# Two programs behind one branch: the odd cores' program is put first, the steps get new places, and each head says which engine subtracts its maximum

## The edit

It does four things. The condition of the branch is turned round, so that LATE lies directly behind it and EARLY behind the jump. The load of x (512 KB) is issued behind the two small loads that the embedding needs. Which engine subtracts a head's maximum is read from a list for each plan: in LATE 47 of 112 subtractions lie on VectorE, where the rule before put 32; in EARLY 41 of 96, where it put 28. Both tables of slot numbers are new; a few of their lines are shown.

```diff
-VECTOR_FIRST, VECTOR_SHARE = 2, 1
...
 LATE_TIMES = {
...
-    "scores": [154, 266, 390, 497, 605, 710, 811, 924, 1032, 1127, 1294, 1500, 1605, 1731, 1847, 1982, 2079, 2230, 2373, 2511, 2594, 2661, 2738, 2808,
-               2887, 2939, 2994, 3049],
+    "scores": [154, 265, 390, 494, 599, 707, 835, 940, 1073, 1195, 1302, 1435, 1545, 1671, 1829, 1966, 2063, 2130, 2257, 2362, 2486, 2549, 2644, 2718,
+               2836, 2889, 2943, 2993],
...
-    "store": [3573],
+    "store": [3520],
...
+    "shifts_by_vector": [0, 3, 4, 5, 15, 16, 18, 19, 20, 24, 26, 28, 29, 30, 32, 35, 36, 37, 40, 42, 48, 52, 58, 63, 66, 68, 69, 71, 73, 74, 76, 77, 78, 79, 83, 87, 91, 92, 96, 98, 104, 105, 106, 107, 108, 109, 111],
 }
...
     def __init__(self, part):
+        self.vector_shifts = set(part.times["shifts_by_vector"])
...
         for name, slots in part.times.items():
+            if name == "shifts_by_vector":
+                continue
             for i, slot in enumerate(slots):
...
     def by_vector(self, n):
 
-        return n % 4 >= G - (VECTOR_FIRST if n < H else VECTOR_SHARE)
+        return n in self.vector_shifts
...
         def branch(eng, part, program):
 
-            with eng.If(part < 1):
+            with eng.If(part > 0):
+                program(plans[1])
+            with eng.Else():
                 program(plans[0])
-            with eng.Else():
-                program(plans[1])
...
-            sp.dma_start(res[:, :, :], x_dram).then_inc(x_in, 16)
             sp.dma_start(step_i[:, :], a["step"].to_broadcast([P, 1])).then_inc(step_in, 16)
             sp.dma_start(freq_sides[:, :], shape_dram).then_inc(step_in, 16)
+            sp.dma_start(res[:, :, :], x_dram).then_inc(x_in, 16)
```

More of the change, by code:

```diff
@@ L83 @@
     "project_v0": [159, 234],
-    "keep_v0": [203, 276],
+    "keep_v0": [198, 276],
     "condition_rows": [292],
@@ L88 @@
     "modulate": [369, 425, 481],
[L89 to L99, removed]
@@ L100 @@
-    "add_max": [124, 141, 158, 183, 230, 247, 264, 289, 393, 415, 432, 457, 501, 522, 539, 565, 609, 630, 647, 664, 713, 734, 751, 768, 862, 884, 901,
[4 rows of a table removed]
-    "from_max": [141, 158, 195, 216, 250, 265, 301, 312, 414, 438, 449, 474, 521, 546, 556, 582, 629, 653, 678, 681, 736, 760, 780, 785, 880, 904,
[4 rows of a table removed]
-    "turn": [194, 225, 269, 283, 327, 358, 389, 402, 429, 462, 496, 510, 536, 570, 604, 617, 644, 677, 711, 725, 751, 775, 824, 855, 908, 935, 964,
[3 rows of a table removed]
-    "exponent": [207, 239, 283, 296, 340, 371, 402, 427, 451, 476, 510, 534, 559, 583, 617, 642, 666, 696, 725, 749, 793, 807, 838, 869, 923, 948,
[4 rows of a table removed]
@@ L119 @@
[L119 to L141, removed]
@@ L142 @@
-    "store": [2822, 3172, 3387],
-    "ready_gelu": [2895],
-    "hold_warm": [2939, 2970, 3002, 3015, 3098],
+    "add_mask": [38, 63, 89, 115, 140, 166, 191, 217, 243, 268, 294, 319, 345, 401, 457, 513, 539, 564, 590, 615, 641, 667, 692, 718, 743, 778, 818,
+                 844, 870, 895, 921, 946, 972, 998, 1023, 1049, 1074, 1100, 1126, 1151, 1185, 1225, 1251, 1276, 1302, 1328, 1353, 1379],
+    "scores": [97, 203, 336, 439, 564, 663, 783, 908, 1036, 1147, 1278, 1388, 1525, 1603, 1739, 1851, 1919, 1990, 2086, 2180, 2354, 2457, 2566, 2677],
@@ new lines @@
+    "values": [367, 470, 533, 616, 742, 859, 994, 1179, 1337, 1422, 1561, 1668, 1771, 1863, 1933, 1983, 2122, 2194, 2308, 2377, 2524, 2714, 2788, 2856],
+    "keep_context": [396, 499, 560, 642, 768, 886, 1021, 1205, 1371, 1449, 1587, 1694, 1782, 1873, 1944, 1995, 2138, 2210, 2325, 2393, 2575, 2737,
+                     2810, 2881],
+    "turn_context": [411, 514, 586, 650, 776, 956, 1034, 1215, 1385, 1458, 1600, 1707, 1789, 1897, 1957, 2021, 2151, 2232, 2352, 2419, 2584, 2762,
+                     2836, 2889],
@@ new lines @@
+    "divide": [429, 521, 603, 658, 793, 971, 1041, 1231, 1410, 1513, 1621, 1714, 1812, 1913, 1968, 2034, 2158, 2265, 2363, 2426, 2609, 2769, 2843,
+               2896],
+    "add_max": [124, 141, 158, 183, 230, 247, 264, 289, 363, 380, 397, 417, 466, 482, 499, 539, 591, 612, 629, 646, 690, 707, 724, 766, 810, 826, 847,
[4 rows of a table added]
+    "from_max": [141, 158, 175, 200, 250, 264, 281, 306, 383, 409, 438, 441, 486, 512, 517, 556, 614, 629, 648, 667, 716, 740, 778, 789, 839, 859,
[4 rows of a table added]
+    "turn": [194, 225, 269, 283, 327, 358, 389, 402, 416, 430, 461, 492, 505, 523, 555, 589, 638, 652, 691, 704, 731, 764, 810, 823, 850, 881, 930,
[3 rows of a table added]
@@ new lines @@
+    "exponent": [213, 239, 293, 319, 340, 372, 402, 416, 430, 454, 474, 505, 530, 543, 569, 602, 661, 674, 704, 728, 753, 777, 826, 839, 864, 895,
[4 rows of a table added]
+    "load_tile": [207, 239, 283, 296, 340, 372, 402, 416, 430, 443, 474, 505, 519, 536, 569, 602, 651, 666, 704, 718, 745, 777, 823, 837],
+    "turn_channels": [686, 1264, 1732, 2050, 2446, 2909],
+    "keep_channels": [695, 1283, 1741, 2062, 2460, 2924],
+    "output": [713, 1358, 1751, 2210, 2548, 2944],
+    "add_output": [736, 1381, 1782, 2236, 2570, 2967],
@@ new lines @@
+    "inv_std": [768, 1413, 1814, 2268, 2602, 2999, 1175, 1762, 2208],
+    "normalise": [786, 1431, 1828, 2281, 2618, 3011, 1187, 1776, 2224],
+    "after_norm": [802, 1441, 1838, 2290, 2627, 3020],
+    "turn_rows": [805, 1444, 1912, 2372, 2702, 3077, 1201, 1792, 2245],
+    "keep_rows": [815, 1454, 1922, 2382, 2716, 3087, 1211, 1802, 2255],
+    "inner": [832, 890, 939, 968, 1472, 1498, 1543, 1583, 1939, 1961, 2004, 2028, 2395, 2421, 2476, 2500, 2737, 2764, 2812, 2839, 3100, 3122, 3144,
+              3167],
@@ new lines @@
+    "outer": [1016, 1068, 1094, 1121, 1621, 1648, 1690, 1712, 2069, 2100, 2134, 2158, 2586, 2610, 2636, 2660, 2927, 2962, 3023, 3045, 3217, 3239,
+              3261, 3283],
+    "add_inner_bias": [912, 992, 1522, 1605, 1984, 2050, 2444, 2522, 2786, 2861, 3144, 3189],
+    "activate": [927, 1010, 1541, 1620, 2001, 2069, 2538, 2580, 2887, 2931, 3204, 3217],
+    "gate_inner": [947, 1025, 1553, 1634, 2015, 2081, 2625, 2634, 2926, 2996, 3217, 3230],
+    "add_outer": [1143, 1734, 2180, 2682, 3068, 3306],
@@ L145 @@
+    "set_x1": [1209, 1772, 2218],
+    "project_qk": [1228, 1815, 2268],
+    "project_v": [1310, 1879, 2334],
+    "add_heads_bias": [1269, 1855, 2309],
+    "keep_v": [1334, 1902, 2356],
+    "store": [2698, 3083, 3321],
+    "ready_gelu": [2852],
+    "hold_warm": [2878, 2896, 2918, 2980, 3087],
+    "shifts_by_vector": [9, 10, 13, 15, 19, 22, 24, 25, 26, 27, 30, 32, 33, 36, 41, 44, 45, 46, 47, 50, 51, 52, 53, 54, 56, 57, 60, 64, 67, 70, 73, 74, 76, 79, 80, 81, 86, 87, 92, 93, 95],
 }
@@ L150 @@
     "keep_k0": [111, 159],
-    "project_v0": [176, 222],
-    "keep_v0": [227, 261],
+    "project_v0": [176, 220],
+    "keep_v0": [218, 261],
     "condition_rows": [297],
-    "keep_condition": [339],
+    "keep_condition": [342],
     "measure_mask": [0, 38, 76, 124],
     "modulate": [369, 425, 481, 537],
-    "add_mask": [38, 63, 89, 115, 140, 166, 191, 217, 243, 268, 294, 319, 345, 401, 457, 513, 569, 595, 620, 646, 671, 697, 723, 748, 774, 799, 825,
-                 859, 899, 925, 950, 976, 1001, 1027, 1053, 1078, 1104, 1129, 1155, 1181, 1206, 1232, 1257, 1283, 1317, 1343, 1368, 1402, 1428, 1468,
-                 1493, 1519, 1545, 1570, 1596, 1621, 1647, 1673, 1698, 1724, 1749, 1775, 1801, 1826],
@@ L175 @@
-    "from_max": [198, 215, 240, 274, 313, 328, 361, 386, 437, 462, 472, 497, 545, 569, 580, 605, 652, 677, 701, 704, 759, 802, 817, 809, 863, 915,
[4 rows of a table removed]
-    "turn": [213, 257, 288, 332, 345, 381, 412, 426, 452, 486, 520, 533, 560, 593, 627, 641, 667, 701, 734, 748, 774, 833, 864, 878, 895, 946, 973,
[4 rows of a table removed]
-    "exponent": [228, 270, 302, 345, 359, 394, 426, 450, 474, 499, 533, 558, 582, 607, 641, 665, 690, 719, 748, 772, 791, 847, 882, 904, 928, 960,
[4 rows of a table removed]
-    "load_tile": [226, 270, 302, 345, 359, 394, 426, 439, 466, 499, 533, 547, 573, 607, 641, 654, 681, 714, 748, 761, 788, 847, 878, 892, 909, 960,
-                  986, 1017, 1068, 1099, 1128, 1163, 1190, 1258, 1285, 1299, 1330, 1357, 1388, 1402],
@@ L192 @@
-    "merge_max": [2652, 2726, 2808, 2870, 2939, 2994, 3048, 3109],
-    "weigh": [2662, 2736, 2818, 2880, 2949, 3012, 3058, 3119],
-    "rescale": [2675, 2742, 2831, 2893, 2963, 3026, 3069, 3130],
-    "turn_channels": [761, 1280, 1754, 2364, 3235],
-    "keep_channels": [784, 1296, 1763, 2375, 3244],
-    "output": [793, 1326, 1870, 2391, 3253],
-    "add_output": [817, 1354, 1893, 2417, 3276],
-    "inv_std": [849, 1392, 1925, 2449, 3308, 1307, 1871, 2391, 2802],
-    "normalise": [861, 1422, 1956, 2462, 3320, 1319, 1886, 2403, 2815],
@@ L201 @@
-    "after_norm": [883, 1452, 1965, 2471, 3329],
-    "turn_rows": [873, 1522, 2062, 2525, 3329, 1384, 1910, 2430, 2824],
-    "keep_rows": [893, 1532, 2080, 2535, 3339, 1400, 1920, 2440, 2837],
```

(59 more changed lines are left out.)

## What the kernel has to compute

```python
# layer 0
emb = silu(sin_emb(timestep)) @ W_ada + b_ada
scale, shift = split(emb)
x = ln(src) * (1 + scale) + shift
scores = einsum('bhqd,bhkd->bhqk', q / sqrt(16), k) + attention_bias
scores = where(src_mask, -inf, scores)
ctx = einsum('bhqk,bhkd->bhqd', softmax(scores), v)
x = x + (ctx @ Wo + bo)
x = x + (gelu2(h @ W1 + b1) @ W2 + b2)          # h = ln(x) * g2 + beta2
# layer 1: the same with a causal mask, no bias, exact gelu
x1 = x + attention(layernorm(x))
x2 = x1 + ff(layernorm(x1))
out = x + gate_score * (x2 - x)
```

## The kernel as it stood

| what | value |
| --- | --- |
| median of 3 runs | 208.13 us (207.81 to 210.0) |
| profiled execution: time, span of its slowest core (core 1) | 209.32 us, 207.5 us |
| spans of even cores 0, 2, 4, 6 | 189.2, 188.9, 187.9, 189.8 us |
| spans of odd cores 1, 3, 5, 7 | 207.5, 204.3, 205.9, 204.9 us |
| core 1, busy share of PE, DVE, ACT, POOL | 85%, 68%, 58%, 46% |
| core 1, shares of the chain that ended last | PE 61%, DVE 16%, issue 10%, ACT 8%, DMA 3% |
| core 1, first matmul (line 738) after idle named issue | 11.5 us |
| ACT idle named issue before its activation of line 636, cores 1, 3, 5, 7 | 6.0, 1.0, 3.6, 2.9 us |
| core 1, PE at line 846 (turn) waiting for ACT at line 666 (subtraction) | 5.7 us in 7 waits |
| core 1, DMA of freq_sides in the chain | 5.48 us from 1.77 us on |
| core 1, DVE busy in 20:40, 40:60, 120:140, 140:160 us | 17.2, 17.7, 14.6, 12.0 us of 20 |

### One profiled run, no edit

How to read it: one execution, slowest core, us unless ns; L and a number is a source line. 1 busy time by engine, 2 the same in 40 slices (tenths; PEclk the granted TensorE clock), 3 DMA queues, 4 the chain that set the end, 5 groups by cost and what they waited for, 6 DMA issues and landing times.

```text
span 207.5 us, 4785 instructions; the slowest of 8 cores (187.9 to 207.5 us)
## 1 busy us (share of the span) xinstructions
PE 177.3 (85%) x1664; PEld 123.9 (60%) x1664; DVE 142.1 (68%) x463; ACT 120.0 (58%) x276; POOL 95.7 (46%) x102
## 2 busy tenths in 40 slices
PE   0075996998788899999999799999989998987893
PEld 0033643655554677677778567797767866443492
DVE  0243599889977989969589968856465877772321
ACT  0234141467777787768678467777565667886120
POOL 3010099949999799969999822000120000000300
PEclk9999699999999999999999999999999999999999
DMA  3899999999699995536200000000000000000000
GB/s 101 251 248 247 298 296 308 330 315 331 198 317 341 300 334 173 174 114 193 81 5 2 0 3 0 3 0 3 0 2 3 0 5 0 2 3 0 0 3 25
DMA packets 13031, 25.98 MB, mean 125 GB/s; under 512 B 1864, under 2 KB 3016, under 8 KB 12488
## 3 DMA queue, kind: packets, MB, share of 16 engines
q1 hardware_dynamic: 13000, 25.59, 40.1%
HBM read 25.46 MB, written 0.13 MB: 123 GB/s over the span
## 4 chain that ended last, share of the span: by engine, by line
PE 61%; DVE 16%; issue 10%; ACT 8%; DMA 3%; POOL 1%; SPq 0%; DVEq 0%; ACTq 0%
PE psE L846 14%; PE psS L835 8%; PE psM L865 7%; PE psD L908 7%; PE psD L924 6%; DVE tiles L1072 3%; DMA freq_sides<-shape_table 3%; PE psD L937 3%; ACT prob L676 2%; ACT tiles L666 2%; PE psD L945 2%; PE psS L924 2%; DVE mask_neg L1029 2%; PE psD L885 1%; PE psM L871 1%
## 5 line engine op out<-in xcount | busy, mean ns | idle before, releaser
L587 POOL TENSOR_TENSOR tiles<-tiles,mask_neg 128x512 f32<-128x512 f32 x64 | 77.0, 1237 | 11.6 <-DVE mask_neg L1029 11.6
L676 ACT ACTIVATE prob<-psE 128x512 f32<-128x512 f32 (+2 forms) x112 | 52.5, 475 | 30.3 <-PE psE L846 29.3
L846 PE MATMUL psE<-ident,tiles 128*128 128x128 f32 x320 | 54.0, 280 | 6.2 <-ACT tiles L666 5.7
L846 PEld LDWEIGHTS psE<-ident,tiles 128*128 128x128 f32 x320 | 37.1, 141 | 24.2 <-ACT prob L676 13.3
L666 ACT ACTIVATE tiles<-tiles,rmax 128x512 f32<-128x512 f32 (+2 forms) x80 | 45.7, 592 | 7.8 <-DVE rmax L1072 7.6
L1072 DVE CUSTOM_DVE_ANT_0 tiles<-psS,tiles 128x512 f32<-128x512 f32 x64 | 41.7, 684 | 4.0 <-PE psS L835 3.9
L602 POOL TENSOR_TENSOR rstd<-var_eps,neg_half 128x1 f32<-128x1 f32 x9 | 4.9, 549 | 72.5 <-DVE var_eps L1128 72.5
L835 PE MATMUL psS<-keys,queries 32*128 32x512 f32 (+2 forms) x224 | 25.1, 518 | 0.4 <-DVE rmax L1072 0.2
L865 PE MATMUL psM<-prob,vx 128*32 128x128 f32 x640 | 23.3, 277 | 1.7 <-DVE ctxn L1123 0.9
L1082 DVE TENSOR_SCALAR tiles<-tiles,rmax 128x512 f32<-128x512 f32 (+2 forms) x32 | 21.3, 666 | 0.7
L865 PEld LDWEIGHTS psM<-prob,vx 128*32 128x32 f32 x640 | 15.8, 109 | 7.0 <-ACT prob L676 3.4
(11 more groups left out here) (126 smaller groups left out, 205.7 us busy)
## 6 DMA issues: line engine op xcount, KB each, us to landing
tiles<-in_bias SPq DMA_DIRECT2D x64, 256.0 KB, 8.1
w<-in_w SPq DMA_DIRECT2D x4, 1024.0 KB, 12.1
rows<-in_rows SPq DMA_DIRECT2D x2, 384.0 KB, 9.2
res<-in_x SPq DMA_DIRECT2D x1, 512.0 KB, 4.9
prob<-in_wada SPq DMA_DIRECT2D x1, 512.0 KB, 6.3
work<-in_wqk SPq DMA_DIRECT2D x1, 512.0 KB, 8.6
wv<-in_wv SPq DMA_DIRECT2D x2, 256.0 KB, 9.6
wo<-in_wo SPq DMA_DIRECT2D x2, 256.0 KB, 8.0
```

The lines of the kernel that those rows point to most:

```text
L587: pool.tensor_tensor(tiles[:, i % RING, :], tiles[:, i % RING, :], mask_neg[:, t, :], ALU.add).then_inc(masked, 1)
L676: act.activation(prob[:, g % PROBS, j, 0:w, :].rearrange("p k q -> p (k q)"), psE[:, n % 2, 0:w * P], ACT.Exp, scale=-1.0)\
L846: mm = pe.transpose(psE[:, n % 2, k * P:(k + 1) * P], tile[:, k * P:(k + 1) * P], ident[:, :])
```

## A guess before measuring

The slowest odd cores, with their late start and then mostly TensorE's chain, were taken to set the end. The terms summed as 208.1 - 7 + 1 - 1 - 2 = 199.1 us; likeliest 199.2 us, range 195.8 to 203.2 us.

## Measured

The kernel now needs 3.0% less time.

The kernel after took 201.63 us (median of 4 runs, 201.41 to 203.94) against 208.47 us before, run beside it: a ratio of 0.970, 95% interval 0.962 to 0.977. That is 6.8 us less by the medians; 199.2 us was forecast, with a range of 195.8 to 203.2 us.

A forecast was written before the change was run, and what follows sets the result against it.

The forecast's parts named there:

- the start of the odd cores: From kernel start to the first modulated rows: with LATE directly behind the branch, the slowest core gains about 7 us.
- new waits on bias tiles: Steps after the start on the odd cores: new waits for bias tiles take back perhaps 1 us of the gain.
- The small loads first: Before the embedding: issuing the small loads first saves perhaps 1 us more, capped by the copy of wqk.
- New order and lists: Subtractions of the maximum in LATE: 2 us credited, as TensorE waited 5.7 us for such subtractions of ScalarE.
- The price of a moved subtraction: The 15 subtractions moved in LATE: 592 ns each on ScalarE become 666 ns each on VectorE.
- The way to no gain: Layer 0: moved subtractions add 10 us to VectorE; if all delayed the scores, the end would be at 209 us.
- The count of 4 more in layer 0: Of the 15 subtractions that LATE's lists move from ScalarE to VectorE, 4 lie in layer 0.
- Even cores: End of the even cores: they inherit the 8.65 us late start, end at about 198 us and hardly set the limit.

## Afterwards

### Why the prediction was right on the whole and wrong in three of its terms

**Main cause, as forecast: the start of the odd cores.** Two programs lie behind one branch, and the engines of a core whose program lies behind the jump stand for some microseconds (GpSimd excepted); the change put the odd cores' program directly behind the branch. The odd cores hold 112 pairs of tile and head, the even ones 96, and set the end. With the branch alone turned round the kernel took 201.04 us against 209.21 us (ratio 0.963, 0.952 to 0.974); with it alone turned back the changed kernel took 209.87 us (ratio 1.003). So the turned branch is the whole measured gain. With the branch alone turned the slowest core's first modulated rows (the first large step of ScalarE) moved from 23.28 to 14.61 us and its end from 207.5 to 198.8 us.

**The size of the start's gain was a little too small.** The prediction gave it 7 us and took 1 us off for new waits on bias tiles, 6 us net. The branch alone brought 8.2 us by the medians, 7.7 us by the ratio (0.037 x 209.21), and nothing was lost on the way: the odd cores took 184.1 to 184.3 us from the modulated rows to the end, against 184.0 to 185.1 us before. The 1 us of new waits is the part that did not come.

**The small loads first: forecast 1 us, measured nothing.** The embedding did begin sooner, at 3.5 to 4.0 us, but VectorE's next steps also need the table bqk, whose load is issued behind x and two 512 KB weights; the work on it began at 11.0 to 12.7 us either way, and the modulated rows came at 14.5 us on average with the small loads first and at 14.6 us with x first. With x loaded first again the kernel took 202.14 us against 201.63 us, and by their ratios (0.964 and 0.970) it was not slower at all. The step that failed: the prediction put the cap on this saving at the copy of wqk (the first projection's weight), and VectorE's own wait for bqk, which core 0 showed for 0.67 us already before, was passed over.

**New order and lists: forecast 2 us together, measured nothing, because one gains and the other loses.** With old tables and the old rule beside the turned branch and new load order the kernel took 201.51 us (ratio 0.967), with both new 201.63 us (0.970), and with the new tables but the old rule 199.33 us (0.953, 0.946 to 0.960). So the order is worth about 3 us (0.967 - 0.953 = 0.014 of 209 us) and the lists cost about 3.5 us (0.970 - 0.953 = 0.017); by the intervals of the ratios either figure may be off by 2 us. The prediction credited the lists because TensorE waited 5.7 us for ScalarE's subtractions. That wait did fall, to 1.9 us, but most of the fall came of the order: with the new tables and the old rule it was 2.1 to 3.5 us. And with the lists new ones came: for VectorE's subtractions (1.9 to 2.4 us on the odd cores), for its maxima (1.5 us), for its gating product (1.0 us). From 60 to 80 us of core 5 VectorE was busy 19.57 of 20 us with the lists and ScalarE only 10.61.

**The price of a moved subtraction was mis-sized.** 666 ns against ScalarE's 592 ns were means over all tile sizes and over the whole kernel. In layer 0, where GpSimd adds masks nearly without a pause, a 128x512 subtraction took VectorE 1047 ns (40 to 80 us), against ScalarE's median of 713 ns over all sizes; once GpSimd was done it took VectorE 485 ns. The way to no gain that the prediction named, moved subtractions delaying the scores, was real in kind and smaller than the 10 us feared. It struck where the subtractions were dearest: between the 16th and the 48th pair the lists put 7 more on VectorE, and those 32 pairs took 52.2 to 52.6 us instead of 48.2 to 48.4 us. From the 64th to the 80th pair they put 6 more there and it cost nothing (20.9 to 21.0 us either way). The count of 4 more in layer 0, which the forecast gave, is what is left of 3 fewer in the first 16 pairs and 7 more in the next 32.

**Even cores: forecast about 198 us, measured 191.9 to 193.3 us.** They do inherit the late start (modulated rows of core 0 at 21.46 us instead of 14.63 us), yet end only 2.5 to 4.6 us later. Two things make the difference to the forecast. Their rows came 5.7 to 6.8 us later, not the 8.65 us read off one pair of cores. And the even cores' new tables and lists, to which the forecast gave nothing, took 2.2 us off the rest: 171.8 to 171.9 us from those rows to the end, against 174.0 to 174.1 us with the branch alone turned, where the even cores ended at 193.0 to 195.5 us. Here the lists help: with the old rule the same stretch took 172.7 to 172.8 us.

**What stays open.** The lists lose their time in the first 48 pairs and none behind, but lists that keep the old rule there and move subtractions only behind it were not tried. Nor was it tried whether number or bunching counts: 5 more subtractions in one run of 16 pairs cost 2.1 us and 2 more in the next cost 2.0 us. That the page of the far program is what the engine waits for is argued from GpSimd's short program and from the stop moving with the jump; no run changed the length of a program.

### What to carry to other kernels

When two programs lie behind one branch and one of them sets the end, put that one directly behind the branch: here it was worth 8 us of 209, and moving common work ahead of the branch was worth only about 1, as a stop of 4 to 7 us then came behind that work. Before work is moved between engines, read its price by tile size and stretch, not from the mean of a group: the same subtraction cost VectorE 1047 ns beside a busy GpSimd and 485 ns beside an idle one. When several changes are timed as one, a total that matches the best single part may hide a loss: here the changed kernel without its lists was faster than with them (ratio 0.953 against 0.970). And before such a list is judged, lay the two traces over one another at the same pair: the loss here sat in 32 of 112 pairs.

### What the runs showed of the hardware that was not expected

The stop at a jump varies from core to core with the same code, and there can be a second one some microseconds into the far program. ScalarE stood before line 636, a step of the embedding, 6.0, 1.0, 3.6 and 2.9 us with idle named issue on the four odd cores before. With the new tables and the branch turned back ScalarE had no such stop, but VectorE stood 3.2 to 3.7 us before the statistics of x (line 999). What sets the place was not tried.

The subtraction on VectorE (a tensor-scalar operation, both sides in SBUF) took 1.9 to 2.6 times as long beside GpSimd's additions as without them. By form and stretch on core 5 after, first 24 to 76 us, then 100 to 113 us:

```profile
L1085 DVE TENSOR_SCALAR tiles<-tiles,rmax 128x512 f32<-128x512 f32 x15 | 13.7, 915 | 0.1
```

```profile
L1085 DVE TENSOR_SCALAR tiles<-tiles,rmax 128x512 f32<-128x512 f32 x2 | 2.5, 1274 | 0.0
```

(GpSimd was busy 46.4 of 52 us in the first stretch and 11.9 of 13 us in the second) and from 115 to 160 us, when GpSimd had finished the masks and was busy 3.1 of 45 us:

```profile
L1085 DVE TENSOR_SCALAR tiles<-tiles,rmax 128x512 f32<-128x512 f32 x2 | 1.0, 485 | 0.0
```

The loads of the DMA are not the reason. From 100 to 120 us, which holds the stretch with 1274 ns, they had ended (length, busy us of PE, its weight loads, DVE, ACT, POOL, clock, DMA share 0.01, GB/s):

```profile
100.00:120.00 20.00, 19.99 (x221) 15.78 (x223) 17.27 (x49) 13.43 (x28) 14.44 (x14) 1.00 0.01 2
```

The addition with the maximum, which reads its scores from PSUM, held 682 ns from 24 to 76 us and took 687 ns from 115 to 160 us. The Trainium skill, "SBUF — State Buffer", section "SBUF: two separate sides", says that VectorE and GpSimd share one pair of ports as an exclusive lock that is held for a whole instruction, and that a VectorE operation needs it in a 2-port mode or, against a GpSimd operation that reads SBUF, with two inputs in SBUF. The traces agree as far as they go: 1047 ns for the subtraction beside GpSimd and 485 ns without, and no change for the addition. In which mode the subtraction ran they don't show, and no run took GpSimd's additions away.

The granted clock fell for some microseconds on some cores. On core 7 after it was 0.63 from 12 to 16 us, behind the warm-up matmuls, and 0.77 from 28 to 32 us, so both stretches were in part at the lower of the two levels, 1.2 GHz; before the first TensorE was busy 4.00 of 4 us (8 to 12), before the second 2.94 of 4 us (24 to 28). The two stretches (length, busy us of PE, its weight loads, DVE, ACT, POOL, clock, DMA share, GB/s):

```profile
12.00:16.00 4.00, 2.93 (x16) 2.47 (x16) 2.42 (x11) 1.27 (x3) 0.00 (x0) 0.63 1.01 333
28.00:32.00 4.00, 2.86 (x11) 2.45 (x12) 3.42 (x8) 1.93 (x3) 4.00 (x4) 0.77 1.05 324
```

Core 5 stayed at 1.00. From the modulated rows to `add_max` of the 16th pair core 7 took 32.9 us and core 5 31.1 us, and from there to the end 153.7 and 153.6 us: the whole 1.8 us between them (186.6 and 184.8 us) arose in the stretch with the falls. An earlier start alone does not bring them: with the branch alone turned all odd cores stood at 1.00 up to 60 us, and with the branch turned back in the kernel after, cores 1 and 7 had 0.62 to 0.95 from 32 to 40 us and took 32.8 us to the 16th pair too. Nor does every fall cost: on core 3 of that kernel the clock was 0.74 from 20 to 24 us and 0.83 from 24 to 28, and it took 31.1 us to that pair.
